# The first stage's product of probabilities and values, from one fp32 product to three fp32r passes

### What does this kernel compute?

```python
q, k = apply_rope(q), apply_rope(k)
logits = jnp.einsum('bhid,bhjd->bhij', q, k) * SCALE
logits = jnp.einsum('bhij,gh->bgij', logits, Wpre)
attn = jax.nn.softmax(logits, axis=-1)
attn = jnp.einsum('bhij,gh->bgij', attn, Wpost)
out = jnp.einsum('bhij,bhjd->bhid', attn, v)
out = out.transpose(0, 2, 1, 3).reshape(b, n, DIM) @ Wout.T + bout
x = x + _layernorm(out_of_the_layer_on_layernorm(x))
```

### Which lines change?

The product of probabilities and values becomes three fp32r passes, as the logits are. Each transposed tile is now copied by ScalarE (rounded to fp32r, `probsT` hi), and VectorE subtracts that from the PSUM bank for the remainder (`probsT` lo), in each step after the maximum. ScalarE also normalises the odd tiles, ahead of its exp, and rounds the weighted values (`vg` hi); GpSimd makes the weighted values (`vgf`) and their remainder (`vg` lo). `wo` and `fw` are laid out in the second stage's part of SBUF.

```diff
             wpre_s = sb("wpre_s", [P, A_HEADS], actx)
             qf = sb("qf", [P, SEQ], actx)
             qg = [sb(f"qg_{n}", [P, 2, SEQ], actx, F32R) for n in ("hi", "lo")]
-            vg = sb("vg", [P, 2, TILES, DIM], actx)
+            vgf = sb("vgf", [P, 2, TILES, DIM], actx)
+            vg = [sb(f"vg_{n}", [P, 2, TILES, DIM], actx, F32R) for n in ("hi", "lo")]
             probs = sb("probsA", [P, 4, SEQ], actx)
             nmx = sb("nmx", [P, 4], actx)
             sums = sb("sums", [P, 4], actx)
             rsum = sb("rsum", [P, 4], actx)
-            probsT = sb("probsT", [P, 2, TILES, SEQ], actx)
+            probsT = [sb(f"probsT_{n}", [P, 2, TILES, SEQ], actx, F32R) for n in ("hi", "lo")]
             oT = sb("oT", [P, SEQ], actx)
             ys = sb("ys", [P, TILES, DIM], actx)
             x1s = sb("x1s", [P, TILES, DIM], actx)
...
                         pool.tensor_tensor(qg[1][:, g % 2, :], qf[:, :], qg[0][:, g % 2, :],
                                            ALU.subtract).then_inc(s_qg, 4)
 
+                    def weigh_v(b, g):
+
+                        base = 64 * b
+                        w = wpost[:, g:g + 1, :].unsqueeze(3).to_broadcast([P, TILES, A_HEADS, A_HD])
+                        pool.tensor_tensor(
+                            vgf[:, g % 2, :, :].rearrange("p t (h e) -> p t h e", e=A_HD),
+                            vA[:, bass.ds(TILES * (b % 2), TILES), :].rearrange("p t (h e) -> p t h e", e=A_HD),
+                            w, ALU.mult).then_inc(s_vgf, 4)
+
+                    def low_v(b, g):
+                        base = 64 * b
+                        at_least(pool, s_vgh, base + 4 * g + 4)
+                        pool.tensor_tensor(vg[1][:, g % 2, :, :], vgf[:, g % 2, :, :], vg[0][:, g % 2, :, :],
+                                           ALU.subtract).then_inc(s_vg, 4)
+
                     def body(b, first=False, last=False):
                         base = 64 * b
                         pool.wait_ge(s_v, base + 64)
                         for g in range(A_HEADS):
+                            weigh_v(b, g)
                             if g < A_HEADS - 2:
                                 weigh_q(b, g + 2)
                             elif not last:
                                 if g == A_HEADS - 2:
                                     pool.wait_ge(s_qk, base + 128)
                                 weigh_q(b + 1, g + 2 - A_HEADS)
-
-                            at_least(pool, s_av, base + 4 * (g - 1))
-                            w = wpost[:, g:g + 1, :].unsqueeze(3).to_broadcast([P, TILES, A_HEADS, A_HD])
-                            pool.tensor_tensor(
-                                vg[:, g % 2, :, :].rearrange("p t (h e) -> p t h e", e=A_HD),
-                                vA[:, bass.ds(TILES * (b % 2), TILES), :].rearrange("p t (h e) -> p t h e", e=A_HD),
-                                w, ALU.mult).then_inc(s_vg, 4)
+                            low_v(b, g)
                             if first and g < 4:
 
                                 pool.tensor_tensor(
...
                                           start=False, stop=True).then_inc(s_lg, 1)
                             f = s - 3
                             if not (first and f < 0) and not (tail and f >= 0):
-                                pe.wait_ge(s_pn, base + f + 1)
-
-                                if f % 2 == 0:
-                                    at_least(pe, s_pe_dve, base + f)
+                                if f % 2:
+                                    pe.wait_ge(s_pn_act, base + f + 1)
                                 else:
-                                    at_least(pe, s_pe_act, base + f - 1)
+                                    pe.wait_ge(s_pn_dve, base + f + 2)
+                                at_least(pe, s_pt_lo, base + f - 1)
                                 for j in range(TILES):
                                     last_mm = pe.transpose(TBK[f % 2][:, j * P:(j + 1) * P],
                                                            probs[:, f % 4, j * P:(j + 1) * P], ident[:, :])
...
                             h, j = divmod(s - 8, TILES)
                             if not (first and h < 0) and not (tail and h >= 0):
                                 if j == 0:
-                                    pe.wait_ge(s_pe_dve, base + 4 * h + 4)
-                                    pe.wait_ge(s_pe_act, base + 4 * h + 4)
+                                    pe.wait_ge(s_pt_lo, base + 4 * h + 4)
                                     pe.wait_ge(s_vg, base + 4 * h + 4)
                                     if h == 0:
                                         at_least(pe, s_ot, base)
-                                pe.matmul(OB[:, :], vg[:, h % 2, j, :], probsT[:, h % 2, j, :],
-                                          start=(h == 0 and j == 0),
+                                pe.matmul(OB[:, :], vg[0][:, h % 2, j, :], probsT[0][:, h % 2, j, :],
+                                          start=(h == 0 and j == 0), stop=False)
+                                pe.matmul(OB[:, :], vg[0][:, h % 2, j, :], probsT[1][:, h % 2, j, :],
+                                          start=False, stop=False)
+                                pe.matmul(OB[:, :], vg[1][:, h % 2, j, :], probsT[0][:, h % 2, j, :], start=False,
                                           stop=(h == -1 and j == TILES - 1)).then_inc(s_av, 1)
 
                             if s == 9 and not first:
...
                                 act.wait_ge(s_av, base)
                                 nc.scalar.copy(oT[:, :], OB[:, :]).then_inc(s_ot, 64)
                             f = s - 4
-                            if f % 2 == 1 and not (first and f < 0) and not (tail and f >= 0):
+                            if not (first and f < 0) and not (tail and f >= 0):
                                 g, i = divmod(f, TILES)
                                 act.wait_ge(s_pt, base + f + 1)
                                 at_least(act, s_av, base + 4 * (g - 1))
-                                nc.scalar.copy(probsT[:, g % 2, :, i * P:(i + 1) * P],
-                                               TBK[1][:, :].rearrange("p (j q) -> p j q", j=TILES)
-                                               ).then_inc(s_pe_act, 2)
+                                nc.scalar.copy(probsT[0][:, g % 2, :, i * P:(i + 1) * P],
+                                               TBK[f % 2][:, :].rearrange("p (j q) -> p j q", j=TILES)
+                                               ).then_inc(s_pt_hi, 1)
+                            f = s - 2
+                            if f % 2 and not (first and f < 0) and not (tail and f >= 0):
+                                act.wait_ge(s_rc, base + f + 1)
+                                nc.scalar.activation(probs[:, f % 4, :], probs[:, f % 4, :], ACT.Copy,
+                                                     scale=rsum[:, f % 4:f % 4 + 1]).then_inc(s_pn_act, 2)
                             if not tail:
                                 act.wait_ge(s_nm, base + s + 1)
                                 at_least(act, s_pt, base + s - 3)
                                 nc.scalar.activation(probs[:, s % 4, :], LB[s % 4][:, :], ACT.Exp,
                                                      bias=nmx[:, s % 4:s % 4 + 1], scale=1.0,
                                                      accum_out=sums[:, s % 4:s % 4 + 1]).then_inc(s_exp, 1)
+                            g, i = divmod(s, TILES)
+                            if i == 2 and not tail:
+                                act.wait_ge(s_vgf, base + 4 * g + 4)
+                                at_least(act, s_av, base + 4 * (g - 1))
+                                nc.scalar.copy(vg[0][:, g % 2, :, :], vgf[:, g % 2, :, :]).then_inc(s_vgh, 4)
                             if not first:
 
                                 if s == 11:
...
                         for s in range(A_STEPS):
                             g, i = divmod(s, TILES)
                             f = s - 4
-                            if f % 2 == 0 and not (first and f < 0) and not (tail and f >= 0):
-                                h, r = divmod(f, TILES)
-                                dve.wait_ge(s_pt, base + f + 1)
-                                at_least(dve, s_av, base + 4 * (h - 1))
-                                dve.tensor_copy(probsT[:, h % 2, :, r * P:(r + 1) * P],
-                                                TBK[0][:, :].rearrange("p (j q) -> p j q", j=TILES)
-                                                ).then_inc(s_pe_dve, 2)
                             f = s - 2
                             if not (first and f < 0) and not (tail and f >= 0):
                                 dve.wait_ge(s_exp, base + f + 1)
                                 dve.reciprocal(rsum[:, f % 4:f % 4 + 1], sums[:, f % 4:f % 4 + 1]).then_inc(s_rc, 1)
-                                dve.wait_ge(s_rc, base + f + 1)
```

(27 more changed lines are left out.)

### What did one profiled run look like?

The page is one execution under the profiler, slowest core; times in us unless marked ns, Lnnn a source line. Parts: engine busy times, 40 slices in busy tenths (PEclk is TensorE's granted clock), DMA queues, the critical chain, the costliest instruction groups (busy, mean ns, idle before and its releaser), DMA issues. The chain is left out here.

```text
span 5056.6 us, 131643 instructions
## 1 busy us (share of the span) xinstructions
PE 4692.2 (93%) x46304; PEld 3447.9 (68%) x46304; DVE 4356.0 (86%) x9905; ACT 3488.5 (69%) x11058; POOL 2668.9 (53%) x2522
## 2 busy tenths in 40 slices
PE   7999999998999999999999999999999999999997
PEld 4666666665777777777777776777777777776775
DVE  7888888887888888888888888888888888888887
ACT  3444444445777777777777777777777777777775
POOL 5555555554555555555555555555555555555552
PEclk9999999998999999999999999999999999999998
DMA  1000000001111111111111111111112111111111
GB/s 47 3 3 3 3 1 3 3 3 48 44 46 42 45 46 51 44 44 46 43 52 46 44 43 46 51 45 44 46 41 55 46 41 46 44 49 44 44 43 55
DMA packets 106089, 188.91 MB, mean 37 GB/s; under 512 B 20064, under 2 KB 26976, under 8 KB 105056
## 3 DMA queue, kind: packets, MB, share of 16 engines
q1 hardware_dynamic: 105440, 180.50, 13.5%
HBM read 25.23 MB, written 4.19 MB: 6 GB/s over the span
## 5 line engine op out<-in xcount | busy, mean ns | idle before, releaser
L1048 ACT ACTIVATE pr<-SB,nms,inv 128x96 f32<-128x96 f32 x3072 | 1280.0, 426 | 431.1 <-DVE nms L1218 430.2
L741 POOL TENSOR_TENSOR pr<-pr,rs 128x384 f32<-128x384 f32 x768 | 634.9, 827 | 1562.1 <-DVE rs L1227 1562.1
L725 POOL TENSOR_TENSOR rot<-rot,t 128x512 f32<-128x512 f32 x768 | 1001.7, 1304 | 5.2 <-DVE t L1139 5.2
L790 PE MATMUL Q<-whi,xs_hi 128*128 128x512 f32 x1152 | 555.4, 482 | 160.5 <-DVE kT L1156 157.3
L1014 ACT ACTIVATE sq<-Q 128x512 f32<-128x512 f32 x768 | 460.2, 599 | 333.1 <-PE Q L792 305.4
L1048 ACT ACTIVATION_READ_ACCUMULATOR pr<-SB,nms,inv 128x1 f32 x3072 | 612.0, 199 | 0.0
L1137 DVE TENSOR_TENSOR rot<-Q,tab 128x512 f32<-128x512 f32 x768 | 531.3, 692 | 25.9 <-ACT sq L1014 23.5
L834 PE MATMUL OB<-prT,v 96*64 96x64 f32 x12288 | 527.2, 228 | 0.6 <-ACT prT L1062 0.6
L352 PE MATMUL OB<-probsT,vg 128*128 128x512 f32 x1024 | 526.5, 597 | 0.0
L1211 DVE TENSOR_REDUCE SB<-SB 128x4 f32<-128x384 f32 x768 | 429.3, 559 | 109.5 <-PE SB L820 103.0
L1139 DVE TENSOR_TENSOR t<-Q,tab 128x512 f32<-128x512 f32 x768 | 522.9, 681 | 0.0
(11 more groups left out here) (147 smaller groups left out, 10451.0 us busy)
## 6 DMA issues: line engine op xcount, KB each, us to landing
v<-vt SPq DMA_DIRECT2D x384, 192.0 KB, 2.6
v<-vt SPq DMA_DIRECT2D x384, 128.0 KB, 2.4
v<-vt SPq DMA_DIRECT2D x288, 64.0 KB, 1.9
stage<-in_next SPq DMA_DIRECT2D x47, 224.0 KB, 2.9
v<-vz SPq DMA_DIRECT2D x96, 64.0 KB, 1.9
fw<-in_fw SPq DMA_DIRECT2D x6, 537.0 KB, 4.5
wo<-in_wo SPq DMA_DIRECT2D x6, 512.0 KB, 4.8
x_scratch<-x1s SPq DMA_DIRECT2D x8, 256.0 KB, 2.0
```

Of the source, the lines that this page charges most:

```text
L725: pool.tensor_tensor(rot[:, c, :], rot[:, c, :], t2[:, c % 2, :], ALU.add).then_inc(S["rot0"], 1)
L741: pool.tensor_tensor(pr[:, k % 2, :, :], pr[:, k % 2, :, :], rs[:, k % 2, :].unsqueeze(2).to_broadcast([P, 4, KEYS]), ALU.mult).then_inc(S ...
L790: pe.matmul(dst, hi, whi[:, cols], start=True, stop=False)
L1048: nc.scalar.activation(pr[:, k % 2, unit, :], SH[:, h, j * KEYS:(j + 1) * KEYS], ACT.Exp, bias=nms[:, k % 2, unit:unit + 1], scale=inv[:, ...
```

### How fast was the old version?

| | before |
|---|---|
| median of 3 runs | 5059.53 us (5058.79 to 5059.67) |
| the profiled execution | 5058.74 us, span 5056.6 us |
| busy over the span | PE 4692.2 us (93%), DVE 4356.0 (86%), ACT 3488.5 (69%), POOL 2668.9 (53%) |
| first stage, 100 to 1150 us | PE 1012.52 us, DVE 878.78, ACT 500.16, POOL 568.14 |
| steps in the stretch 400 to 800 us | 181 |

### What happened to the run time?

Change in run time: +3.9%.

The kernel became slower: 5257.38 us median (5256.28 to 5260.76) against 5059.6 us (5058.79 to 5059.75), a ratio of 1.0393 with a 95% interval of 1.038 to 1.0406. The change costs 198 us.

The account below looks back on a forecast made before the run. The prediction took TensorE to bound the first stage, with VectorE as loaded after the change. It summed -85 + 45 + 5 = -35 us and forecast 5022 us, between 4975 and 5075, faster with chance 0.72.

Parts of the forecast that it names:

- ScalarE's added work: First stage: ScalarE, at 1.06 us a step, takes on about 0.75 by estimate and stays below the bound.
- the gain in TensorE's pace: First stage: three passes replace a 0.88 us product at 0.72, saving 0.16 to 0.17 us a step, at most 85 us.
- Lumps of side work: First stage, VectorE's layer norms, rotations, value copies: late remainders stall the next transposes, taking back half TensorE's gain, 45 us.
- Its extra subtraction: First sequence: GpSimd's added subtraction meets the weight splitting and costs perhaps 5 us.
- The rival, a ring over three engines: First stage: remainder, maximum, exp and copy hold transposes every step; step 2.27 us, kernel 5090 us; slower given 0.16.
- The second stage: The part of the kernel after the first stage: claimed not to move.

### Why was the prediction wrong?

**The main cause.** The kernel became 198 us slower almost wholly because ScalarE's queue now stops once a head for a buffer that TensorE frees one step later. The change lets ScalarE round a head's weighted values into one of two buffers, behind the exp of the head's third tile. The buffer is free only when the last product of the head two before is done, and TensorE issues that product one step later. The stop lasts 1.7 us on average (64.3 us in 38 waits between 400 and 800 us). Behind it three things run in series: the rounding (0.62 us), ScalarE's rounded copy of a transposed tile (0.58 us) and VectorE's remainder, the tile less that copy (0.69 us). TensorE is idle about 1.3 us a head (55.6 us in 42 waits) until its next transposes can start. With this copy alone moved one step later the kernel took 5069.1 us instead of 5257.4: 188 us of a loss of 198. With four buffers instead of two and the copy left in its place it took 5091.5 us.

**The step that failed.** The prediction put ScalarE's added work at about 0.75 us a step and concluded that it stays below the bound. Its busy time did: 88.72 of 136 us. The work itself also grew about as priced, from 1.05 to 1.70 us a step (190.69 us in 181 steps and 258.82 us in 152, between 400 and 800 us). But the step priced the new copies only by their durations and never asked what each waits for, and ahead of which work in the queue it waits. The sum had no term for this wait, and the wait is worth the 188 us that moving the copy gave back.

Without the wait the forecast would still have missed in its sum: in the kernel with the later copy the gain in TensorE's pace is 49 us instead of 85, and side work takes back 59 us instead of 45 + 5, so that the first stage is 10 us slower and not 35 us faster. That its 5069.1 us lies between 4975 and 5075 us is luck. (The forecast's own sum, 5059.5 - 35, is 5024.5 us and not 5022, and half of 85 is 42.5 and not 45.)

**What TensorE gains.** Predicted 0.165 us a step from three passes instead of one fp32 product. A step without a wait takes 1.83 us against 2.00 to 2.03, so the gain is there, a little larger. But a quiet head, one with no layer norm, rotation or projection beside it, went only from 8.06 to 7.68 us in the kernel with the later copy, 0.10 us a step, because one of its four steps takes 2.11 us and another 1.90. In the trace the remainder ahead of that long step stands behind a normalisation that takes 0.95 us beside a GpSimd instruction instead of 0.49; no run took this away. The Trainium skill ("FP8 and Floating Point Precision", TensorE Precision Notes) says that true fp32 takes four passes through the array; the trace comes near it, 0.88 us a product being 3.7 times the 0.24 us from one fp32r pass to the next.

**Lumps of side work.** VectorE's layer norms, rotations and copies of the values come bunched in some steps, and were predicted to take back 45 us through late remainders. Right in kind, too small in size. From the third logits pass of the first step to that of the last, the first stage takes 1118.1 us before the change and 1127.7 us with the later copy. At the pace of quiet heads its 128 heads would take 1032 us before (128 x 8.06) and 983 us with the later copy (128 x 7.68), 49 us less; the rest, lumps and projections, grew from 86 to 145 us, by 59 us. That is why the kernel even without the wait is not faster. The timeline of the kernel with the later copy shows the mechanism, right behind the statistics of a layer norm on VectorE and, in the second part, behind the splitting of the rotated keys:

```profile
625.74 0.68 DVE L550 TENSOR_REDUCE nmx<-SB 128x1 f32<-128x512 f32 x1
626.34 0.68 DVE L556 TENSOR_TENSOR probsT_lo<-TB,probsT_hi 128x512 fp32r<-128x512 f32 x1
...
627.16 0.63 PE L352 MATMUL TB<-ident,probsA 128*128 128x128 f32 x4 [1.59 <-DVE probsT_lo L556]
```

```profile
553.91 1.09 PE L352 MATMUL TB<-ident,probsA 128*128 128x128 f32 x4 [4.00 <-DVE probsT_lo L556]
```

TensorE waits 1.59 us in the first place for a remainder that came late, because the maximum ahead of it in VectorE's queue had itself been held up by that side work. The second is the longest such wait between 400 and 800 us: at the same step of a sequence the kernel before waited 2.10 us for a normalisation. In the second to the seventh sequence that step takes 6.9 to 7.4 us, against 4.3 to 5.3 before. The clock has a share in it: behind the idle 4.00 us the passes start 0.40 to 0.43 us apart instead of 0.23, and the granted clock from 549.5 to 556.8 us is 0.77, where the stretch 577 to 600 us has 1.00. This account of the lumps is read from traces; no run took the lumps away.

**GpSimd.** Its extra subtraction, the remainder of the weighted values, was predicted to cost perhaps 5 us, in the first sequence only. With that remainder cut to 8 of 512 columns, and the copy moved, the kernel took 5049.9 us, 19 us less than with the move alone. By the traces it acts through VectorE: with the move alone no other engine waits for GpSimd between 40 and 1150 us, but the mean of VectorE's 256 normalisations is 804 ns, against 656 ns with the small remainder. No run separates this path from others.

**The rival, a ring over three engines.** The prediction named as the way to a slower kernel, at 5090 us, that the remainder, in one ring with maximum, exp and copy, holds the transposes in every step. The measured loss falls into one step of four and is gone with the buffer's wait, so it is not that ring. A ring exists in another order, over ScalarE and VectorE: with the remainder at the start of VectorE's step the kernel took 5632.0 us, and 5674.1 us with the later copy as well.

**The second stage** does not move, as predicted: from its first matmul to the end it takes 3881.9 us before the change and 3883.3 us after, at the same mean clock of 0.99.

### What carries over to other kernels?

For each instruction that a change puts into an engine's queue, write down what ends its wait and in which step of the pipeline that is issued; a wait for a later step of another engine stops all the work behind it, however small the instruction and however idle the engine. With two buffers, put the write at a place of the queue that is reached only when the last reader is done anyway, or take another buffer. And when a full engine becomes faster, price the side work of the next engine in the stretches where it comes, not by its share.

### What did the runs show of the hardware?

VectorE's normalisation from SBUF to SBUF depends on GpSimd far more than its mean before the change (565 ns) lets see: 485 to 490 ns alone, often 0.93 to 0.95 us when it starts beside a running GpSimd instruction, up to 1.58 us at the worst of the changed kernel. Maximum (0.66 to 0.70 us) and remainder (0.67 to 0.69 us), which read PSUM, kept their times beside the same instructions. The Trainium skill ("SBUF — State Buffer", Who interferes with whom) states that VectorE's tensor_scalar, where it uses both ports, and GpSimd lock each other out of a shared pair of ports, and that an instruction with at most one SBUF input outside those modes does not contend. The trace agrees in kind: maximum and remainder did not lengthen, and, with the small remainder, a normalisation that started 0.37 us into a GpSimd instruction of 1.04 us ended 0.28 us behind it, where a full lock would give 0.49.
